# Layer 0, pairs 1 to 7: the convolution's last tap moved from TensorE to GpSimd and VectorE

### What does this kernel compute?

```python
xIOw = x @ in_proj_w.T                                   # 3072 channels and 16 decays
y = conv1d(xIO, conv_w, kernel=4, causal, per channel)   # four taps
xIO = y + conv_b
xs, I, O = split(xIO, 3)                                 # 1024 channels each
out = ssd(O, w, I, xs, chunk=64) @ out_proj_w.T          # chunked scan along the sequence
```

### What does the change do?

For pairs 1 to 7 (84 cv units) PE multiplies taps 0 to 2 only, and `dg` is built for three taps. GpSimd multiplies the unshifted `xraw` by the weight of the last tap into `xtap` (two f32 buffers of 512). DVE, in place of ACT, evicts the unit: PSUM plus bias plus `xtap`, in one instruction, at the unit's place in DVE's list. Pair 0 keeps four taps and ACT. The semaphore `r_ev` now counts ACT's evictions only; `c_ev` counts DVE's and `xt_set` GpSimd's products. GpSimd's weight loads are laid between its products.

```diff
+RORDER = sorted(RING, key=RING.get)
+BY_DVE = [u for u in RORDER if u[0] == "cv" and u[1] >= 1]
+BY_ACT = [u for u in RORDER if u not in BY_DVE]
+ACT_DONE = {u: n + 1 for n, u in enumerate(BY_ACT)}
+TAP = {u: n for n, u in enumerate(BY_DVE)}
...
+        xtap = P.sb_at("xtap", [128, 2, 512], F32, WEV + 2 * KB)
...
+        def wait_evicted(eng, unit):
+            if unit in TAP:
+                eng.wait_ge(c_ev, TAP[unit] + 1)
+            else:
+                eng.wait_ge(r_ev, ACT_DONE[unit])
...
                 if r >= 2:
-                    pe.wait_ge(r_ev, r - 1)
+                    wait_evicted(pe, RORDER[r - 2])
...
                     pe.wait_ge(dg_set, m + 1)
-                    for k in range(4):
+                    wait_evicted(pe, ("ip", q, u))
+                    taps = 4 if q == 0 else 3
+                    for k in range(taps):
                         ins = pe.matmul(ps, dg[:, m % 2, k, :],
                                         xraw[:, m % 2, b * 512 + k:b * 512 + k + 512],
-                                        start=(k == 0), stop=(k == 3))
+                                        start=(k == 0), stop=(k == taps - 1))
...
         def act_unit(act, unit):
             kind, q, u = unit
+            if unit in TAP:
+                return
...
                 if kind == "ip":
+                    if m >= 5:
+                        act.wait_ge(xt_set, TAP[("cv", (m - 2) // 3, ((m - 2) % 3) * 4 + b)] + 1)
...
-                dve.tensor_tensor(dg[:, m % 2],
-                                  ident[:, None, :].broadcast_to([128, 4, 128]),
-                                  cw[:, ct, :, None].broadcast_to([128, 4, 128]),
+                taps = 4 if q == 0 else 3
+                dve.tensor_tensor(dg[:, m % 2, 0:taps],
+                                  ident[:, None, :].broadcast_to([128, taps, 128]),
+                                  cw[:, ct, 0:taps, None].broadcast_to([128, taps, 128]),
                                   ALU.mult).then_inc(dg_set, 1)
+            elif unit in TAP:
+                n, r = TAP[unit], RING[unit]
+                j, b = divmod(u, 4)
+                dve.wait_ge(r_mm, r + 1)
+                dve.wait_ge(xt_set, n + 1)
+                dst = (xcO[:, :], xcI[:, q % 2, :], xcX[:, q % 2, :])[j]
+                dve.scalar_tensor_tensor(dst[:, b * 512:(b + 1) * 512],
+                                         pR[:, (r % 2) * 512:(r % 2) * 512 + 512],
+                                         cb[:, CT[j] + q:CT[j] + q + 1], xtap[:, n % 2, :],
+                                         ALU.add, ALU.add).then_inc(c_ev, 1)
...
+        def pool_tap(pool, unit):
+            kind, q, u = unit
+            j, b = divmod(u, 4)
+            m, n = q * 3 + j, TAP[unit]
+            wait_evicted(pool, ("ip", q, u))
+            if n >= 2:
+                pool.wait_ge(c_ev, n - 1)
+            pool.tensor_scalar_mul(xtap[:, n % 2, :],
+                                   xraw[:, m % 2, 3 + b * 512:3 + b * 512 + 512],
+                                   cw[:, CT[j] + q, 3:4]).then_inc(xt_set, 1)
...
         def pool_layers(pool):
...
+            for m in range(4):
+                pool_weights(pool, m)
+            m = 4
+            for unit in BY_DVE:
+                while m < 24 and RING[ip_last(m - 4)] < RING[unit]:
+                    pool_weights(pool, m)
+                    m += 1
+                pool_tap(pool, unit)
```

More of the change, by code:

```diff
@@ L482, in build_program @@
         zero_set, dg_set = sem("zero_set"), sem("dg_set")
+        c_ev, xt_set = sem("c_ev"), sem("xt_set")
         r_mm, r_ev, t_mm, t_ev = sem("r_mm"), sem("r_ev"), sem("t_mm"), sem("t_ev")
@@ L605, in pe_unit @@
             if kind == "tO":
-                pe.wait_ge(r_ev, RING[("cv", q, 2 * u + 1)] + 1)
+                wait_evicted(pe, ("cv", q, 2 * u + 1))
                 src, lo = xcO[:, :], u * 1024
             elif kind == "tI":
-                pe.wait_ge(r_ev, RING[("cv", q, 4 + 2 * u + 1)] + 1)
+                wait_evicted(pe, ("cv", q, 4 + 2 * u + 1))
                 src, lo = xcI[:, q % 2, :], u * 1024
@@ L670, in pe_scores @@
             hp, g = divmod(s, 4)
-            pe.wait_ge(r_ev, RING[("cv", hp, 8 + g)] + 1)
+            wait_evicted(pe, ("cv", hp, 8 + g))
             if s >= 1:
@@ L832, in pe_layer0 @@
             pe.wait_ge(t_ev, N_TB)
-            pe.wait_ge(r_ev, N_RING)
+            pe.wait_ge(r_ev, len(BY_ACT))
+            pe.wait_ge(c_ev, len(BY_DVE))
             for tt in range(NT):
@@ L1464, in sp_middle, with ip_last, pool_weights @@
                                  ).then_inc(xm_ld[tt % 4], 16)
+        def ip_last(m):
+            return ("ip", m // 3, (m % 3) * 4 + 3)
+        def pool_weights(pool, m):
+            q, j = divmod(m, 3)
+            if m >= 4:
+                pool.wait_ge(r_mm, RING[ip_last(m - 4)] + 1)
+            pool.dma_start(out=ipw[:, m % 4], in_=W["ipw"][CT[j] + q]).then_inc(ipw_ld[m % 4], 16)
+            if m == 8:
+                pool.dma_start(out=opw[:], in_=W["opw"]).then_inc(opw_ld, 16)
+        def pool_tap(pool, unit):
[8 more added lines that the diff above has]
+                                   cw[:, CT[j] + q, 3:4]).then_inc(xt_set, 1)
         def pool_layers(pool):
@@ L1468, in pool_layers @@
             pool.dma_start(out=wgT[:], in_=W["wg"]).then_inc(wa_ld, 16)
[L1469 to L1477, removed]
+            for m in range(4):
[6 more added lines that the diff above has]
+                pool_tap(pool, unit)
+            while m < 24:
+                pool_weights(pool, m)
+                m += 1
             for c in range(64):
```

### What does the profiler show before the change?

How to read it: one execution, slowest core, us unless ns; L and a number is a source line. 1 busy time by engine, 2 the same in 40 slices (tenths; PEclk the granted TensorE clock), 3 DMA queues, 4 the chain that set the end, 5 groups by cost and what they waited for, 6 DMA issues and landing times.

```text
span 2474.5 us, 36904 instructions; the slowest of 8 cores (2453.4 to 2474.5 us)
## 1 busy us (share of the span) xinstructions
PE 2210.6 (89%) x12042; PEld 1016.6 (41%) x12272; DVE 1489.9 (60%) x2003; ACT 960.8 (39%) x1175; POOL 334.3 (14%) x346
## 2 busy tenths in 40 slices
PE   2899997999999999999999999059899999978898
PEld 2455554444444444444444454033333333323443
DVE  5355555757657575756657433658677777767322
ACT  5455553430010101010010122165578778874665
POOL 0000000000000000000000344021121111114500
PEclk9999997999999999999999999589999999999999
DMA  5131130979999999999999555961222220125112
GB/s 158 48 57 18 23 48 14 242 127 173 166 169 170 171 154 152 153 153 153 152 153 154 172 205 184 283 233 28 64 64 60 60 60 23 43 48 132 40 52 85
DMA packets 69876, 287.26 MB, mean 116 GB/s; under 512 B 18352, under 2 KB 18624, under 8 KB 51264
## 3 DMA queue, kind: packets, MB, share of 16 engines
q0 software_dynamic: 32928, 186.97, 42.6%
q1 hardware_dynamic: 36048, 97.81, 11.8%
q10 hardware_dynamic: 720, 0.09, 0.0%
HBM read 395.25 MB, written 45.88 MB: 178 GB/s over the span
## 4 chain that ended last, share of the span: by engine, by line
PE 76%; DVE 7%; ACT 5%; issue 5%; DMA 4%; DVEq 2%; SPq 0%; another core or an unknown queue 0%; ACTq 0%; POOL 0%; POOLq 0%
PE pR L1052 12%; PE pY L1052 12%; PE pG L1052 12%; PE pR L591 4%; ACT eS L1691 4%; PE pY L1677 4%; PE pY L1681 3%; PE pR L597 3%; PE pY L1912 2%; PE pS L1562 2%; PE pT L1562 2%; PE pG L1662 2%; PE pR L1662 2%; PE pG L1298 2%; PE pR L1298 2%
## 5 line engine op out<-in xcount | busy, mean ns | idle before, releaser
L1708 DVE TENSOR_TENSOR eS<-eS,toep 128x1024 bf16<-128x1024 bf16 (+2 forms) x456 | 343.3, 770 | 135.1 <-ACT eS L1691 131.3
L1052 PE MATMUL pY<-wout,win 128*128 128x512 bf16 x1342 | 321.2, 379 | 2.8 <-DVE x1b L1017 1.1
L1052 PE MATMUL pR<-wout,win 128*128 128x512 bf16 x1340 | 320.5, 379 | 1.8 <-DVE wsel L1272 0.3
L1052 PE MATMUL pG<-wout,win 128*128 128x512 bf16 x1330 | 319.9, 380 | 1.9 <-DVE wsel L1272 0.2
L1691 ACT ACTIVATE eS<-pR 128x1024 bf16<-128x1024 f32 (+2 forms) x228 | 222.2, 975 | 124.9 <-PE pR L1662 104.0
L1691 ACT ACTIVATE eS<-pG 128x1024 bf16<-128x1024 f32 (+3 forms) x228 | 225.8, 990 | 21.6 <-PE pY L1681 14.3
L1272 DVE TENSOR_TENSOR wacc<-pG,wacc 128x1024 f32<-128x1024 f32 x128 | 156.8, 1225 | 108.8 <-PE pG L1052 108.3
L1272 DVE TENSOR_TENSOR wacc<-pY,wacc 128x1024 f32<-128x1024 f32 x128 | 156.8, 1225 | 100.6 <-PE pY L1052 99.6
L1272 DVE TENSOR_TENSOR wacc<-pR,wacc 128x1024 f32<-128x1024 f32 x128 | 156.8, 1225 | 87.6 <-PE pR L1052 86.4
L1052 PEld LDWEIGHTS pY<-wout,win 128*128 128x128 bf16 x1368 | 133.8, 98 | 163.1 <-issue 3.1
L1052 PEld LDWEIGHTS pR<-wout,win 128*128 128x128 bf16 x1368 | 133.6, 98 | 161.8 <-issue 1.3
(11 more groups left out here) (306 smaller groups left out, 3094.7 us busy)
## 6 DMA issues: line engine op xcount, KB each, us to landing
win<-w_in POOLq DMA_DIRECT2D x64, 1024.0 KB, 11.3
wout<-w_outT POOLq DMA_DIRECT2D x64, 1024.0 KB, 17.0
toep<-toep SPq DMA_DIRECT2D x8, 1984.0 KB, 8.8
xs<-x SPq DMA_DIRECT2D x16, 512.0 KB, 5.7
yA<-ys_rows SPq DMA_DIRECT2D x16, 512.0 KB, 8.3
yB<-ys_rows SPq DMA_DIRECT2D x16, 512.0 KB, 9.6
invb<-inv SPq DMA_DIRECT2D x64, 128.0 KB, 2.9
out<-xres SPq DMA_DIRECT2D x16, 512.0 KB, 2.6
```

The source lines that it names most:

```text
L1052: ins = pe.matmul(acc[n % 3][:, nh * 512:(nh + 1) * 512], win[c % 3][:, a, dt * 128:(dt + 1) * 128], wout[c % 3][:, a, nh * 512:(nh + 1) * ...
L1708: dve.tensor_tensor(es, es, toep[:, p % 2, :, off + lo:off + hi], ALU.mult).then_inc(sc_al, 1)
```

### How fast was the old version?

| what | value |
|---|---|
| time, median of 3 runs | 2473.27 us (2472.44 to 2474.6) |
| the profiled execution's own time | 2476.0 us |
| span in its profile, slowest of 8 cores | 2474.5 us (fastest core 2453.4) |
| PE busy | 2210.6 us (89%) |
| DVE busy | 1489.9 us (60%) |
| ACT busy | 960.8 us (39%) |
| POOL busy | 334.3 us (14%) |
| PE, DVE, ACT, POOL busy in 240 to 300 us | 57.83, 34.38, 30.34, 2.11 us of 60 |
| granted TensorE clock in 120 to 360 us | 1.00 of full speed |

### Did it help?

New time over old: 1.0198, so slower.

The changed kernel takes 2521.85 us (2519.15 to 2525.97, four runs) where the kernel before, run beside it, takes 2472.86 us: a ratio of 1.0198, 95% interval 1.0181 to 1.0216. It is 49 us slower.

The account below looks back on a forecast made before the run. PE, busy about 97%, seemed to set the pace, but DVE's strict list delays units at group ends: 3.0 + 0.5 - 1.9 = +1.6 us a pair, +11 us over seven pairs, giving 2484 us, range 2464 to 2499.

Parts of the forecast that it names:

- The eviction at a group's end holds the next unit's bank for 1.0 us, three times a pair.: At three group ends a pair, DVE evicts only after `Ytm`; the next convolution unit starts 1.0 us later, 3.0 us a pair.
- Behind the first group's end the scaling of the transposed O adds 0.5 us a pair, an estimate.: After a pair's first group end, DVE also has the transposed O's scaling: an estimated 0.5 us more a pair.
- The other nine units cost nothing.: The nine units of a pair away from group ends lose nothing to DVE's evictions and keep their 1.9 us saving.
- loss from evictions: DVE's evictions at group ends: 3.0 + 0.5 us a pair, before the saved matmuls are taken off.
- The saved tap brings 0.215 us in each of 84 units, 18 us.: On PE, 84 convolution matmuls of about 0.215 us go, 12 a pair: 2.6 us a pair, 18 us in all.
- GpSimd's product is hidden, since ACT's eviction and the product take 2.3 us and the unit's matmuls end 3 us after the projection.: GpSimd's product, 1348 ns, should add nothing: with ACT's eviction about 2.3 us, against about 3 us for the unit's matmuls.
- The strongest way to the other side, evictions in DVE's gaps, 2462 us.: Group-end bank wait only some 0.3 us; 18 us saved less 6 to 8, about 2462 us; faster by over 0.2%: 0.24.

### Why the prediction had the direction and not the size

The main cause of the 49 us is the place of the evictions in DVE's list. With three taps on TensorE and no product, moving the evictions from ACT to DVE alone put the end of the scans (the start of the out-projection, mean of the eight cores) off by 36.0 us; three of a pair's twelve units, those that stand behind a group's masks, state and output, made 22.2 of them by themselves. GpSimd's product added 18.3 us, and the missing taps gave back 9.1: 36.0 + 18.3 - 9.1 = 45.2 us at the end of the scans. The remaining 4 us arise later and were not followed up.

- *The eviction at a group's end holds the next unit's bank for 1.0 us, three times a pair.* Right, in mechanism and size. The trace of the changed kernel has the eviction right behind `Ytm` (236.12 + 0.69, then 236.73) and PE waiting 1.32 us; with only these three units on DVE there were 21 waits of 1.2 us, exactly three a pair. The eviction took 749 ns where 692 stood in the sum.
- *Behind the first group's end the scaling of the transposed O adds 0.5 us a pair, an estimate.* Right. With the nine other units alone on DVE, PE waited 0.48 us once a pair for the eviction behind that scaling, 3.4 us in seven waits.
- *The other nine units cost nothing.* Too low. With these nine alone on DVE the scans ended 7.2 us later than with none, the 3.4 us of the scaling among them. With all twelve on DVE another 6.6 us came on top; PE was then busy for 281.1 us (mean of the eight cores, up to the out-projection), where the same matmuls took 274.4 and 275.3 us with either part alone, and the granted clock on core 3 was 0.98 instead of 1.00. The forecast had no term for a lower clock. Its loss from evictions, 11 + 18 = 29 us before the saving, became 36.
- *The saved tap brings 0.215 us in each of 84 units, 18 us.* This term was twice too large. Three taps with ACT evicting and no product gave 9.1 us. Where PE waits for DVE behind a group's scores, less work on PE only makes the wait longer. On core 3, before the first matmul into `pY` at one group's end, the wait grew from 0.16 to 0.38 us, and from the scores to that matmul it was 3.53 us before and 3.54 with three taps. At the end of the first group two saved taps, 0.43 us, shortened the way from the scores to the state's matmul that waits for DVE by 0.12 us. The rest of what did not come was not followed place by place. That PE was 97% busy did not mean that each of its matmuls was worth its length.
- *GpSimd's product is hidden, since ACT's eviction and the product take 2.3 us and the unit's matmuls end 3 us after the projection.* This step failed most. It cost 18.3 us. The product took 1576 ns where 1348 stood in the sum, but the length was not the point: the forecast counted from the projection and did not look at what stands in front of the product in GpSimd's list. There stood a weight load for which GpSimd waited 5.0 to 5.5 us, until the fourth projection of a channel block was done, so that the third and fourth product came as a pair of 3.1 us, once for each block. With the load moved behind the products 14.5 us came back and the kernel took 2504.77 us; with the product cut to 128 columns all 18.3 did (453.6 us against 454.4 without a product). For DVE the same question had been asked, for GpSimd not.
- *The strongest way to the other side, evictions in DVE's gaps, 2462 us.* The nearest to it is nine units alone on DVE, without a product: the scans then end at 425.6 us, 1.9 us before those of the old kernel. The gaps are there, but not at the group ends.

The range ended at 2499 us; without a product at all the kernel took 2505.75 us, so a hidden product alone would not have brought it inside. From the forecast 11 us to the 45 at the end of the scans: 9 of the saving that did not come, 18 of the product, 7 of the evictions. All three misses lie on one side; the direction did not come from errors that cancel.

The Trainium skill, "SBUF — State Buffer", section "Who interferes with whom", says that a VectorE instruction with two SBUF inputs contends with a GpSimd instruction that reads SBUF. The trace agrees in part: `Ytm`, which has two, took 691 to 694 ns in all 32 cases before and up to 1125 ns after, with the median still at 692. On core 6 the six that took longer, four of them 1.12 us and two about 0.75, ran wholly beside products; eleven that ran beside a product for 0.14 to 0.61 us kept 0.69. The mean of 763 ns between 130 and 360 us makes about 1.3 us over 19 instructions (19 times the 71 ns above 692), an estimate that is too small to be a cause of the loss.

### What carries over to other kernels?

When work moves to an engine with slack, read its list around the new instruction, not its busy share: of a pair's twelve evictions three cost 1.06 us each because they stood behind a group's output, and the other nine 0.11 us on average. Do the same for every engine in the new chain, the one that only helps too: a load that waits 5 us for TensorE, standing in front of a 1.6 us product, cost 14.5 us, and moving one line gave them back. And a matmul taken from an engine that is 97% busy was worth half its length here. Parts measured one by one did not add up: 22.2 and 7.2 us became 36.0 together, as TensorE's granted clock fell only with both.

### What did the runs show of the hardware?

A GpSimd multiplication of 128x512 bf16 by a scalar for each partition into f32 took 1565 ns in the median, one of 128 columns 602: about 2.5 ns a column, estimated from the difference. DVE's eviction of as many columns, with two tensor inputs, took 749 ns. The Trainium skill, "GPSIMD Engine Reference", section "Engine selection", calls GpSimd's one-input operations roughly line-rate; measured here, this one takes twice as long as DVE's with two inputs, and the measurement decides.

TensorE's clock fell where DVE evicts all twelve units, by different amounts. On core 3 the granted clock was 1.00 of 2.4 GHz in 120 to 382 us before. With three taps and no product it was 0.98 in 120 to 409 us with all twelve units on DVE, and 1.00 with only the three group-end units there (120 to 395 us) or only the nine others (120 to 380 us). In the changed kernel it was 0.97 in 120 to 427 us, and 0.99 in 120 to 413 us with the weight load moved behind the products. On core 6 of the changed kernel, behind a wait of 1.32 us, it was 0.50 in 238 to 240 us, the lower level of 1.2 GHz, and eight matmuls took 2.45 us instead of 1.89; behind a wait of 1.21 us it stayed at 1.00 (250 to 254 us). What sets the one apart from the other is not shown.

What the lower clock cost can be estimated from PE's busy time for the same matmuls, from the first state copy to the out-projection, mean of the eight cores: 274.7 us with three taps and ACT evicting, 281.1 us with all twelve units on DVE, 284.5 us in the changed kernel and 278.4 us with the load moved. So about 6.4 of the 36.0 us of the evictions, 3.4 of the product's 18.3 and 6.1 of the 14.5 that came back are the same matmuls at another clock; the rest is time in which PE waits.
